# Causal attention with gated feed-forward: a fifth score bank, a lead of four tiles, and two unrolled engine programs

## What was changed

A fifth bank holds scores. It was the bank into which VectorE wrote the reciprocals of the row sums; these now go to the last two columns of the bank of the even tile of the pair, which is at most 384 columns wide. TensorE makes scores, and VectorE maxima, four tiles ahead, and ScalarE exponentials three ahead. Tile `n` now waits for `low_probs` of tile `n - 5`. Since 32 tiles are no multiple of five banks, the loops of TensorE and ScalarE over the iterations are written out; VectorE's was already.

```diff
-LEAD = 3
+LEAD = 4
+NS = 5
...
-        sBank, tBank, oBank, scratch, rBank = bank[0:4], bank[2:4], bank[4], bank[5], bank[6:8]
+        sBank, tBank, oBank, rBank = bank[0:4] + bank[5:6], bank[2:4], bank[4], bank[6:8]
...
-                dst = sBank[n % 4]
-                if n >= 4:
-                    pe.wait_ge(s_pl, W(it, n - 3, SPI))
+                dst = sBank[n % NS]
+                if n >= NS:
+                    pe.wait_ge(s_pl, W(it, n + 1 - NS, SPI))
...
             scores(0, 2)
+            scores(0, 3)
             for s in range(SPI):
                 step(0, 0, s)
-            with pe.Fori(1, NI - 1) as i:
+            for k in range(1, NI):
                 for s in range(SPI):
-                    step(i, 1, s)
-            for s in range(SPI):
-                step(NI - 1, NI - 1, s)
+                    step(k, k, s)
...
-                if n + 2 < NN:
-                    exps(it, n + 2)
+                if n + LEAD - 1 < NN:
+                    exps(it, n + LEAD - 1)
...
             exps(0, 1)
+            exps(0, 2)
             high_probs(0, 0)
...
-            with act.Fori(1, NI - 1) as i:
+            for k in range(1, NI - 1):
                 for s in range(SPI):
-                    step(i, 1, s)
+                    step(k, k, s)
...
-                dve.reciprocal(scratch[:, 2 * m % 8:2 * m % 8 + 2], sums[:, 2 * m % 8:2 * m % 8 + 2]).then_inc(s_rc, 1)
+                spare = sBank[2 * m % NS][:, S - 2:S]
+                dve.reciprocal(spare, sums[:, 2 * m % 8:2 * m % 8 + 2]).then_inc(s_rc, 1)
                 dve.wait_ge(s_rc, W(it, m + 1, SPI // 2))
-                dve.tensor_scalar(rinv[:, m % 4, :], scratch[:, 2 * m % 8:2 * m % 8 + 2], PS, None, ALU.mult).then_inc(s_ri, 1)
+                dve.tensor_scalar(rinv[:, m % 4, :], spare, PS, None, ALU.mult).then_inc(s_ri, 1)
...
             row_scales(0, 0)
+            row_max(0, 3)
```

More of the change, by code:

```diff
@@ L672, in exps @@
                 act.wait_ge(s_max, W(it, n + 1, SPI))
-                act.activation(sBank[n % 4][:, 0:w], sBank[n % 4][:, 0:w], ACT.Exp, bias=nmax[:, n % 8:n % 8 + 1],
+                act.activation(sBank[n % NS][:, 0:w], sBank[n % NS][:, 0:w], ACT.Exp, bias=nmax[:, n % 8:n % 8 + 1],
                                scale=-1.0, accum_out=sums[:, n % 8:n % 8 + 1])\
@@ L684, in high_probs @@
                     act.wait_ge(s_T[n // 2 % 4], W(it, 16 * (n // 8), 16 * SPI // 8))
-                act.activation(PN[n // 2 % 4][:, f:f + w], sBank[n % 4][:, 0:w], ACT.Identity,
+                act.activation(PN[n // 2 % 4][:, f:f + w], sBank[n % NS][:, 0:w], ACT.Identity,
                                scale=rinv[:, n // 2 % 4, n % 2:n % 2 + 1]).then_inc(s_ph, 1)
@@ L1053, in row_max @@
                 dve.wait_ge(s_S, W(it, n + 1, SPI))
-                dve.tensor_tensor_reduce(sBank[n % 4][:, 0:w], sBank[n % 4][:, 0:w], mask[:, S - w:S], 1.0, -MASKED,
+                dve.tensor_tensor_reduce(sBank[n % NS][:, 0:w], sBank[n % NS][:, 0:w], mask[:, S - w:S], 1.0, -MASKED,
                                          ALU.add, ALU.min, nmax[:, n % 8:n % 8 + 1]).then_inc(s_max, 1)
@@ L1061, in low_probs @@
                 dst, f = PN[n // 2 % 4], first_block(n) * P
-                dve.scalar_tensor_tensor(out=dst[:, f + w:f + 2 * w], in0=sBank[n % 4][:, 0:w],
+                dve.scalar_tensor_tensor(out=dst[:, f + w:f + 2 * w], in0=sBank[n % NS][:, 0:w],
                                          scalar=rinv[:, n // 2 % 4, n % 2:n % 2 + 1],
```

## The computation

```python
xn = layernorm(x)
q  = rms_norm(xn @ wq_a.T) @ wq_b.T            # per head: 128 plain + 64 rotated channels
kv = xn @ wkv_a.T                              # latent 64 + shared rotated key 64
scores = (q_nope . k_nope + q_pe . k_pe) * scale
scores = where(causal, scores, min)
probs  = softmax(scores)
s = (probs @ v) @ wo.T
g = silu(xn @ W_base.T + b_base + lora(top 2 of 8 experts))
return x + s * g
```

## Where the time went without the edit

| | |
|---|---|
| time, median of 3 | 543.02 us (542.09 to 544.05) |
| profiled execution | 542.91 us, span 541.1 us |
| busy: PE, PEld | 476.4 us (88%), 370.4 us (68%) |
| busy: DVE, ACT, POOL | 430.2 (79%), 384.8 (71%), 371.1 us (69%) |
| mean granted TensorE clock | 0.981 |
| score tiles (L506) | first at 57.1 us, last at 510.0 us |

### One profiled run, no edit

How to read it: one execution, slowest core, us unless ns; L and a number is a source line. 1 busy time by engine, 2 the same in 40 slices (tenths; PEclk the granted TensorE clock), 3 DMA queues, 4 the chain that set the end, 5 groups by cost and what they waited for, 6 DMA issues and landing times. The chain is left out here.

```text
span 541.1 us, 11027 instructions
## 1 busy us (share of the span) xinstructions
PE 476.4 (88%) x3088; PEld 370.4 (68%) x3088; DVE 430.2 (79%) x1350; ACT 384.8 (71%) x1049; POOL 371.1 (69%) x316
## 2 busy tenths in 40 slices
PE   4878879997999898989998999899989999999682
PEld 3767667766777676767776777677767776776461
DVE  6897778468888877888788878887888788788786
ACT  3552278457788877887788788877887788888740
POOL 0645737536687867877777787777887787777077
PEclk9999979998999999999999999999999999999897
DMA  7540047626878787868876887687768765897574
GB/s 284 185 124 21 2 82 151 117 57 133 189 130 144 135 186 144 149 124 187 154 151 124 192 155 150 124 184 156 152 115 185 155 129 107 182 151 124 95 198 155
DMA packets 197681, 76.90 MB, mean 142 GB/s; under 512 B 172816, under 2 KB 189840, under 8 KB 197520
## 3 DMA queue, kind: packets, MB, share of 16 engines
q1 hardware_dynamic: 197216, 75.54, 66.7%
q10 hardware_dynamic: 432, 1.00, 0.5%
HBM read 24.60 MB, written 2.10 MB: 49 GB/s over the span
## 5 line engine op out<-in xcount | busy, mean ns | idle before, releaser
L685 ACT ACTIVATE probsHL<-bank,rinv 128x128 f16<-128x128 f32 (+3 forms) x256 | 134.9, 527 | 61.9 <-DVE rinv L1070 47.4
L1062 DVE SCALAR_TENSOR_TENSOR probsHL<-bank,rinv,probsHL 128x128 f16<-128x128 f32 (+3 forms) x256 | 139.6, 545 | 43.0 <-ACT probsHL L685 39.8
L818 POOL TENSOR_TENSOR ql<-q,qh 128x512 fp32r<-128x512 f32 x64 | 82.4, 1287 | 87.4 <-ACT qh L668 87.3
L1054 DVE CUSTOM_DVE_ANT_0 bank<-bank,mask 128x128 f32<-128x128 f32 (+3 forms) x256 | 125.6, 491 | 20.3 <-PE bank L506 20.1
L674 ACT ACTIVATE bank<-bank,nmax 128x128 f32<-128x128 f32 (+3 forms) x256 | 128.1, 501 | 8.5 <-DVE nmax L1054 7.9
L506 PE MATMUL bank<-kTh,qh 128*128 128x128 f32 (+3 forms) x256 | 98.2, 384 | 28.3 <-DVE probsHL L1062 25.9
L506 PEld LDWEIGHTS bank<-kTh,qh 128*128 128x128 f32 x256 | 48.5, 190 | 68.8 <-DVE probsHL L1062 47.7
L792 POOL TENSOR_TENSOR q<-q,CQ 64x512 f32<-64x512 f32 x60 | 77.0, 1283 | 24.0 <-DMA qs<-q 19.3
L506 PE MATMUL bank<-kTl,qh 128*128 128x128 f32 (+3 forms) x256 | 83.3, 325 | 0.0
L506 PE MATMUL bank<-kTh,ql 128*128 128x128 f32 (+3 forms) x256 | 83.3, 325 | 0.0
L795 POOL TENSOR_TENSOR q<-q,qs 64x512 f32<-64x512 f32 x60 | 76.6, 1277 | 4.7
(11 more groups left out here) (122 smaller groups left out, 876.1 us busy)
## 6 DMA issues: line engine op xcount, KB each, us to landing
Wbuf<-in_wp SPq DMA_DIRECT2D x64, 144.0 KB, 3.1
qs<-q SPq DMA_DIRECT2D x120, 64.0 KB, 2.4
Wbuf<-in_wp SPq DMA_DIRECT2D x64, 112.0 KB, 2.9
xin<-in_x SPq DMA_DIRECT2D x8, 256.0 KB, 4.7
probsT<-probsHL SPq DMA_TRANSPOSE x128, 4.0
Wbuf<-in_x SPq DMA_DIRECT2D x1, 2048.0 KB, 10.0
out<-acc SPq DMA_DIRECT2D x8, 256.0 KB, 2.0
Wbuf<-in_wb SPq DMA_DIRECT2D x1, 1024.0 KB, 9.9
```

The costliest lines, as they stand in the source:

```text
L685: act.activation(PN[n // 2 % 4][:, f:f + w], sBank[n % 4][:, 0:w], ACT.Identity, scale=rinv[:, n // 2 % 4, n % 2:n % 2 + 1]).then_inc(s_ph, 1)
L818: pool.tensor_tensor(ql[u % 4][:, :], q32[u % AHEAD][:, :], qh[u % 4][:, :].bitcast(f32), ALU.subtract)\
L1054: dve.tensor_tensor_reduce(sBank[n % 4][:, 0:w], sBank[n % 4][:, 0:w], mask[:, S - w:S], 1.0, -MASKED, ALU.add, ALU.min, nmax[:, n % 8:n % ...
L1062: dve.scalar_tensor_tensor(out=dst[:, f + w:f + 2 * w], in0=sBank[n % 4][:, 0:w], scalar=rinv[:, n // 2 % 4, n % 2:n % 2 + 1], in1=dst[:, ...
```

## Expected

The prediction took no engine as full and a score bank's round trip as what holds TensorE. From 543 us it took 25 (19 of waits, 6 of matmuls) and added 2 for the lead-in: 520 us, range 506 to 536.

## On the chip

New time over old: 1.0074, so slower.

The changed kernel takes 547.08 us (546.5 to 549.46, 6 runs) against 542.97 us (542.09 to 544.82, 6 runs) before: ratio 1.0074, 95% interval 1.0054 to 1.0093. It is slower by some 4 us. The profiled execution has a span of 545.2 us and a mean granted clock of 0.984 (before: 541.1 us and 0.981), so TensorE's clock is not the reason.

A forecast was written before the change was run, and what follows sets the result against it.

The forecast's parts named there:

- TensorE's 25.9 us of waits for the low parts: TensorE's wait, in a 65 us middle stretch, for the tile that had the score bank; 19 us was to go.
- matmuls that flow on: TensorE's matmuls that would no longer start again after a wait; an estimated gain of 6 us.
- round trip: A score bank's way through low parts, high parts and scales, said to hold TensorE; one more step gives about 1.7 us.
- no engine is full: Between about 75 and 515 us; in a 65 us stretch TensorE is busy 60.8 us, VectorE 52.1, ScalarE 52.2, GpSimd 49.5.
- The scales were late: High parts wait 47.4 us for scales, as ScalarE makes a pair's second exponential immediately before wanting the scale depending on it.
- The next bound: GpSimd's work and wait per unit, binding after about 0.4 us per unit, 26 us over 64 units, is gained.
- GpSimd's chain: Four GpSimd operations, 5.1 us, plus 1.4 us waiting for ScalarE's copy: 6.5 us of a 6.9 us unit.
- The other side: Fetching written-out programs under busy DMA stalls TensorE 0.4 us per unit beyond the gain: about 568 us; chance of slower 0.06.

## Afterwards

### Why the prediction was wrong

The main cause of the measured outcome is twofold. The fifth bank and the longer lead took nothing off TensorE's wait for a bank (25.9 us before, 27.7 us after) nor off the units that repeat; and the written-out programs cost about 2.6 of the 4.0 us lost, TensorE's alone about 1.6 us (0.8 to 2.6). With TensorE's program come 14 more instruction transfers of 16 KB; that they do the harm by delaying SyncE's DMA issues is read from traces, and was not tried by itself. With TensorE's loop alone written out the kernel took 545.17 us, with both loops 546.43 us, with the whole change 547.08 us, against 542.7 to 543.1 us before.

- **A wait for a bank was read as a lack of banks.** The prediction took 19 us off TensorE's 25.9 us of waits for the low parts, and added 6 us for matmuls that flow on, since each tile would have one more step for its round trip. This is the step that failed: the wait was 27.7 us afterwards. The units that took 7.05, 7.04 and 6.05 us take 7.07, 7.01 and 6.04 us with five banks. The diff shows why the round trip got no slack: in its step `n` TensorE waited for `low_probs` of tile `n - 1` before it made scores of tile `n + 3`, and it now waits for that same tile before it makes scores of tile `n + 4`. Bank and lead grew together, so the wait stayed where it was in both programs. Nor did matmuls flow on for 6 us: the first of a tile's three score products, which is the one that starts after the wait, took 384 ns on average before and 378 ns after, over 256 tiles 1.4 us. And that no engine is full, as the prediction said, was read from an average over 65 us. Two units in a row of the kernel before, by stretch (us, PE busy, PEld, DVE, ACT, POOL, clock, DMA share, GB/s), show TensorE busy all of one and nearly all of the other:

```profile
272.14:278.22 6.08, 6.08 (x39) 4.82 (x38) 5.07 (x18) 4.93 (x15) 5.10 (x5) 1.00 0.66 139
278.22:285.26 7.04, 6.96 (x52) 5.02 (x51) 6.34 (x20) 6.22 (x17) 5.61 (x6) 1.00 0.84 168
```

  A busy TensorE is not one at its peak, so this does not prove a bound, but these units held hardly any wait that a bank could have saved.
- **The scales were late for a second reason.** The prediction held that ScalarE waits for the scales (47.4 us) because it makes the second exponential right before. In VectorE's program the scales also stand behind `low_probs` of the odd tile, which waits for ScalarE's high part just before. In the changed kernel one such turn reads, ScalarE's and VectorE's rows in order of time:

```profile
301.71 0.48 ACT L685 ACTIVATE probsHL<-bank,rinv 128x256 f16<-128x256 f32 x1
...
302.22 0.48 DVE L1064 SCALAR_TENSOR_TENSOR probsHL<-bank,rinv,probsHL 128x256 f16<-128x256 f32 x1 [1.00 <-ACT probsHL L685]
...
302.62 0.17 DVE L1071 RECIPROCAL bank<-sums 128x2 f32<-128x2 f32 x1
302.82 0.16 DVE L1073 TENSOR_SCALAR rinv<-bank 128x2 f32<-128x2 f32 x1
...
303.06 0.58 ACT L685 ACTIVATE probsHL<-bank,rinv 128x384 f16<-128x384 f32 x1 [0.53 <-ACT bank L674]
```

  High part, low part, reciprocal, scale, next high part: 1.35 us from one high part to the next, of which ScalarE idles 0.53 us; before the change the same gap was 0.43 us. The exponential for these scales was long done. Before the change the reciprocal had waited another 0.26 us for it, in the place of the low part, so the reason that the prediction saw was there too, but worth nothing by itself. With the scales moved ahead of that low part in the changed kernel, the wait fell from 45 to 2 us.
- **Even so, nothing was gained by parting them alone.** With the scales moved ahead of the odd tile's low part, the changed kernel took 546.29 us. The idle time went to ScalarE's waits for GpSimd's rotated queries (17.0 to 40.2 us) and for TensorE's query products (15.3 to 39.0 us), and VectorE came to wait 37.9 us for exponentials ahead of the scales. With GpSimd's cosine product left out instead, it took 542.25 us, and with both edits 537.21 us. Then units remain in which TensorE is busy 7.50 of 7.50 us. The gains of 0.8 (within the noise) and 4.8 us apart and 9.9 us together fit limits of nearly one length that take turns within an iteration (the ring of ScalarE and VectorE, the rotation, TensorE itself), which the average shares (TensorE 88%, VectorE 79%) hide. Which of them holds which unit was not shown.
- **The next bound was near, as the prediction said, but it was placed wrongly.** It put GpSimd's chain at 6.5 us a unit and allowed 26 us before that would bind. In some units it bound already: without the cosine product the kernel before took 534.55 us, 8 us less, and unit 41, for one, took 6.43 instead of 7.01 us. But the units that take 7.04 us did not change with that.
- **The other side was named, with the right source and the wrong price.** The prediction weighed that the written-out programs must be fetched while the DMA engines are busy, as a stall of TensorE that would end at 568 us. TensorE did not stall by anything near the 0.4 us per unit: its matmuls' waits without a shown cause, all ahead of the latents' products, rose from 0.2 to 1.2 us in all with the whole change and to 1.7 us with TensorE's program alone. The latter stand at 260, 316 and 371 us, 5 us or more behind the last transfer, and the 0.2 us of the looped kernel at the same place, 261 us. What the traces show beside the transfers is SyncE, whose issues carry weights, transposes and the swap of the queries in one order. A single issue took 1.53 us instead of 0.43, and the unit behind it 8.80 us instead of 6.87; but without any transfer the unit at that place took up to 8.13 us in other iterations of the kernel before, so the one issue accounts for a part of that at most. The longest stretched issue of the changed kernel, 1.64 us at 212 us, cost next to nothing: unit 20 behind it took 6.53 instead of 6.08 us, and by unit 23 all but 0.1 us of that was made up. That the loss comes with TensorE's program is shown: ratio 1.0030 (1.0014 to 1.0047) with 14 more 16 KB transfers, 0.9999 (0.9977 to 1.0022) with ScalarE's program and none more. That it acts through the stretched issues is read from traces in which the two coincide, at 192, 253, 308 and 388 us among others; it was not tried by itself. TensorE's own further waits, 1 to 1.5 us, are as large as the loss that came with its program, and can't be told from it. Some 50 issues of about 1.1 us occur in the kernel before, nearly all of them without a transfer.
- **What stays open.** Between both loops written out (1.0048) and the whole change (1.0074) lie 1.4 us by the ratios, and the intervals overlap. TensorE's weight loads now wait 7.5 us for the low parts of the queries, which they did not before, since the scores ask for them a step earlier; whether that is the rest was not tried. With GpSimd's cosine product left out of both kernels, the whole change cost 1.3%, more than the 0.5% of the written-out loops. And a fifth bank with the old lead of three, which would have moved TensorE's wait back by a tile, was not run; so the bank alone remains untested.

The Trainium skill, page "Runtime: NRT & Kernel Launch", section "Instruction fetch mechanics", says that instructions are refilled in blocks of 16 KB and that TensorE's store holds 2,048 instructions, where most other engines' holds 512. The trace agrees in part: in the looped kernel TensorE's queue shows no transfer between 190 and 450 us, in the written-out one 14 of 16 KB. The same section holds the cost of crossing a block to be mostly hidden; here the loss that came with TensorE's program was 1.6 us (0.8 to 2.6) in 543.

### What to carry to other kernels

Before a buffer is added because an engine waits for one, write down for one step of that engine's program which tile's release it waits for, before and after. If the lead grows by as much as the slots, it is the same tile, and the wait stays. Then follow what each member of the cycle waits for in its own program, and look at single units: an average over unlike units hides those in which an engine is full. A longer lead may allow a reordering, here the scales ahead of the low part, but see whether the pair pays: with the cosine product left out it took 537.21 us, the reordering without the lead 561.71 us, and the kernel with neither of the two 534.55 us. Writing out a loop that would otherwise run without instruction transfers brings them, and in this kernel TensorE's cost 0.3%. Before a slow unit is put down to one event, compare it with the same unit of other iterations.

### What the runs showed of the hardware

- A 16 KB instruction transfer lasts 0.9 to 1.6 us. A DMA issue of SyncE that falls together with one took up to 1.70 us with TensorE's program written out, and up to 1.85 us in the changed kernel without the cosine product, against 0.43 to 0.6 us in most cases and 1.1 us in about one of five.
- Issuing is dear for the queue that does it: a transpose of probabilities mostly holds it 1.2 to 2.0 us, either half of a swap 0.5 to 1.1 us, while the data land 4.0 and 2.4 us after. Before the change SyncE's queue issued from 300 to 316 us with gaps of at most 0.1 us.
- Leaving out 75 us of GpSimd's 371 us of work brought 8 us in the kernel before.
